# First two token tiles in two halves of the contraction, with seven base tiles instead of four

**Profile.** One profiled execution on the slowest core, in us unless ns is written; L12 is line 12 of the kernel. 1 busy time (PEld: TensorE's weight loads), 2 busy tenths in 40 slices (PEclk: granted clock), 3 DMA queues, 4 the chain that ended last, 5 costly groups with the idle time before them and its releaser, 6 DMA issues.

```text
span 1861.2 us, 28290 instructions; the slowest of 8 cores (1855.0 to 1861.2 us)
## 1 busy us (share of the span) xinstructions
PE 1824.0 (98%) x9388; PEld 834.0 (45%) x9388; DVE 1250.6 (67%) x2030; ACT 279.0 (15%) x321; POOL 392.4 (21%) x344
## 2 busy tenths in 40 slices
PE   4899999999999999999999999999999999999999
PEld 1454444444444444444444444444444444444444
DVE  3467756666767666767666767666767666767665
ACT  2444100111111111111111111111111111111110
POOL 3321521221211221211221211221211221211221
PEclk9999999999999999999999999999999999999999
DMA  9995784554445554445554445554445554445551
GB/s 146 155 179 143 207 254 145 159 161 149 133 138 168 159 161 148 134 138 168 159 161 147 135 137 168 159 160 150 133 137 169 159 160 149 134 137 169 159 159 34
DMA packets 102815, 284.58 MB, mean 153 GB/s; under 512 B 11536, under 2 KB 11920, under 8 KB 102672
## 3 DMA queue, kind: packets, MB, share of 16 engines
q1 hardware_dynamic: 53136, 193.22, 34.4%
q10 hardware_dynamic: 37296, 67.27, 11.4%
q0 software_dynamic: 12240, 22.29, 7.9%
HBM read 271.46 MB, written 33.55 MB: 164 GB/s over the span
## 4 chain that ended last, share of the span: by engine, by line
PE 94%; DMA 3%; DVE 1%; issue 1%; POOL 1%; ACT 0%; DVEq 0%; ACTq 0%; POOLq 0%
PE pb L508 45%; PE pb L529 42%; PE pb L405 3%; DMA xn<-xa 2%; PE pb L425 1%; DMA wbuf<-wbp 1%; PE pb L414 1%; PE pb L436 1%; PE pb L466 1%; PE pb L520 0%; POOL xres L1251 0%; DVE pooled L756 0%; DVE gbuf L900 0%; PE pb L486 0%; POOL gbuf L1245 0%
## 5 line engine op out<-in xcount | busy, mean ns | idle before, releaser
L508 PE MATMUL pb<-xn,wbuf 128*128 128x512 bf16 x4064 | 885.1, 379 | 0.4 <-DVE wms L746 0.3
L529 PE MATMUL pb<-xn,wbuf 128*128 128x512 bf16 x3584 | 781.4, 379 | 0.0
L508 PEld LDWEIGHTS pb<-xn,wbuf 128*128 128x128 bf16 x4064 | 394.6, 98 | 472.2 <-issue 1.8
L529 PEld LDWEIGHTS pb<-xn,wbuf 128*128 128x128 bf16 x3584 | 346.2, 98 | 416.1 <-issue 6.3
L1251 POOL TENSOR_TENSOR xres<-xres,gbuf 128x512 f32<-128x512 f32 x127 | 191.5, 1508 | 727.6 <-DVE gbuf L918 717.1
L706 DVE TENSOR_TENSOR sb<-wbuf 128x512 f32<-128x512 bf16 x224 | 207.8, 928 | 154.4 <-ACT wbuf L1148 114.4
L1245 POOL TENSOR_TENSOR gbuf<-gbuf,rbc 128x512 f32<-128x512 f32 x128 | 152.9, 1196 | 636.8 <-ACT gbuf L1171 636.7
L1171 ACT ACTIVATE gbuf<-gbuf,cst_sb 128x512 f32<-128x512 f32 x128 | 92.0, 721 | 854.9 <-DVE gbuf L904 847.3
L1148 ACT CAST wbuf<-stage 128x1024 bf16<-128x1024 f32 x112 | 116.3, 1041 | 592.8 <-issue 531.6
L709 DVE TENSOR_TENSOR sb<-sb 128x256 f32<-128x256 f32 x224 | 145.1, 648 | 23.6 <-DVE sb L706 0.5
L784 DVE TENSOR_TENSOR wbuf<-stage,texp 128x1024 bf16<-128x1024 f32 x128 | 158.0, 1238 | 1.8 <-DMA stage<-wp 1.3
(11 more groups left out here) (117 smaller groups left out, 440.9 us busy)
## 6 DMA issues: line engine op xcount, KB each, us to landing
stage<-mkp SPq DMA_DIRECT2D x128, 512.0 KB, 4.6
stage<-wp SPq DMA_DIRECT2D x128, 512.0 KB, 4.7
stage<-wbp SPq DMA_DIRECT2D x112, 512.0 KB, 4.0
xres<-xa ACTq DMA_DIRECT2D x128, 256.0 KB, 3.2
out<-xres ACTq DMA_DIRECT2D x127, 256.0 KB, 2.2
xn<-xa POOLq DMA_DIRECT2D x64, 256.0 KB, 9.6
wbuf<-wbp POOLq DMA_DIRECT2D x12, 256.0 KB, 11.3
stage<-wbp POOLq DMA_DIRECT2D x4, 256.0 KB, 9.1
```

What stands on the lines that cost most here:

```text
L508: mm = eng.matmul(bank("s", i, t)[:], w[:, kc * 128:(kc + 1) * 128], xq(t, kc), start=kc == 0, stop=kc == NK - 1)
L529: mm = eng.matmul(bank("y", i, t)[:], w[:, kc * 128:(kc + 1) * 128], xq(t, kc), start=False, stop=kc == NK - 1)
```

**Old kernel.**

- time, median of 3 runs: 1861.92 us (1861.73 to 1862.17)
- time of the profiled execution: 1862.58 us
- its span, slowest core (2): 1861.2 us; other cores 1855.0 to 1859.4 us
- granted TensorE clock, mean by core: 0.995 to 0.997
- PE busy: 1824.0 us (98%)
- VectorE (DVE) busy: 1250.6 us (67%)
- GpSimd (POOL) busy: 392.4 us (21%)
- ScalarE (ACT) busy: 279.0 us (15%)
- DMA: 284.58 MB, mean 153 GB/s

**Computes.**

```python
xn = layernorm(x)                                  # x: (2, 8192, 4096) float32
s  = xn @ (W * blockmask(mask)).T                  # 32x32 block kept if its mask sum is > 0
y  = xn @ W_base.T + b_base
z  = einsum('bth,erh->bter', xn, lora_A[active])   # 4 active experts, rank 8
alpha = softmax(log(prior + 1e-12) + (xn @ router_W.T + router_b)[..., active])
y += einsum('bteo,bte->bto', einsum('bter,eor->bteo', z, lora_B[active]) * 2.0, alpha)
x  = x + s * silu(y)
```

**Modification.** Seven base tiles (0 to 6) now take part in the start instead of four. The contraction of token tiles 0 and 1 is split into two halves of 16 chunks. The order of the loads and of TensorE is: first half of tile 0 and then of tile 1, second half of tile 0 and then of tile 1, each with tiles 0 to 6. The product of a half is copied out of its PSUM bank (`h_evac`) and added to the second half later, for tiles 0 to 3 in `y_evac` (one VectorE operation more than before), for tiles 4 to 6 in `r_evac`. The raw products of tiles 4, 5 and 6 with token tiles 0 and 1 go to HBM and come back when these feature tiles have their turn; their base phase then has two token tiles instead of four, and their base weights are loaded a second time for them. Until token tiles 2 and 3 arrive, their places in SBUF hold the half products and the base tiles 4 to 6. TensorE sums the rows of the base tiles 4 to 6 (`tile_sum`), so VectorE's `tree_wb` for them is left out. The number of 128x512 products stays the same.

```diff
+NE = NU + 3
 NR = 4
 NX = 3
 LZC = 40
...
-        put("x", 0, 4 * q + 1)
-        if j == 6:
-            put("b", 0)
+    def half(h):
+        for q in (2 * h, 2 * h + 1):
+            for i in range(NU):
+                put("wb", i, q)
+                put("x", 0, 4 * q + i)
+            if q == 0:
+                put("a")
+        for i in range(NU, NE):
+            put("wb", i, 2 * h)
+            put("wb", i, 2 * h + 1)
+        for j in range(8 * h, 8 * h + 8):
+            put("x", 1, j)
+            if j == 11:
+                put("b", 0)
+
+    half(0)
+    half(1)
     for t in (2, 3):
...
+    early = range(NU, NE)
     starts, evacs = [], []
-    for t in range(NT - 1):
-        starts += [("y", i, t) for i in range(NU)]
+    for t in (0, 1):
+        starts += [("h", i, t) for i in range(NE)]
+        evacs += [("h", i, t) for i in range(NE)]
+    starts += [("y", i, 0) for i in range(NU)] + [("r", i, 0) for i in early]
+    evacs += [("r", i, 0) for i in early] + [("y", 0, 0), ("y", 1, 0), ("y", 2, 0)]
+    evacs += [("r", 4, 1), ("y", 3, 0), ("r", 5, 1), ("r", 6, 1)]
+    starts += [("r", i, 1) for i in early] + [("y", i, 1) for i in range(NU)]
+    evacs += [("y", i, 1) for i in range(NU)]
+    starts += [("y", i, 2) for i in range(NU)]
+    evacs += [("y", i, 2) for i in range(NU)]
     starts += [("y", i, 3) for i in (3, 0, 1, 2)]
-    for t in range(NT - 1):
-        evacs += [("y", i, t) for i in range(NU)]
     for t in range(NT):
         evacs += [("s", 0, t), ("y", t, 3)]
     starts += [("s", 0, t) for t in range(NT)]
@@ -143,6 +150,7 @@
     d_rp = nc.dram_tensor("rp", [128, 512], F32, kind="ExternalInput").ap()
     d_cst = nc.dram_tensor("cst", [128, 224], F32, kind="ExternalInput").ap()
     d_sel = nc.dram_tensor("selc", [128, 59], F32, kind="ExternalInput").ap()
...
+    FIRST_SPLIT = NE + NU
     def sum_y(i):
-        return i if i < NU else 8 + 2 * (i - NU)
+        return i if i < NE else FIRST_SPLIT + NE - NU + 2 * (i - NE)
     def sum_s(i):
-        return NU + i if i < NU else 9 + 2 * (i - NU)
+        return NE + i if i < NE else FIRST_SPLIT + NE - NU + 1 + 2 * (i - NE)
+    def early_tile(i):
+        o = 3 * NK * TB + (8 + 8 * (i - NU)) * TB
+        return xn[:, o:o + D]
+
+    def part(i, t):
+        if t == 1 and i < NU:
+            return gs(i, t)
+        o = (2 * NK + 18 + 2 * i) * TB if t == 0 else (3 * NK + 2 * (i - NU)) * TB
+        return xn[:, o:o + 2 * TB].bitcast(F32)
 
...
+        for t in (0, 1):
+            for e in range(NE - NU):
+                k = t * (NE - NU) + e
+                eng.wait_ge(evac_d, evacuated("r", NU + e, t))
+                eng.dma_start(out=d_raw[t, e], in_=part(NU + e, t)).then_inc(raw_st[k], 16)
...
+            if i < NE:
+                for t in range(2):
+                    e = i - NU
+                    eng.wait_ge(raw_st[t * (NE - NU) + e], 16)
+                    eng.wait_ge(radd_d, s_idx(i - 3, t) + 1)
+                    eng.dma_start(out=gs(i, t), in_=d_raw[t, e]).then_inc(raw_ld[t], 16)
...
+        def base_pair(key, t, j):
+
+            cast_done(eng, "x", t, j)
+            for kc in (2 * j, 2 * j + 1):
+                for i in range(NU):
+                    if t == 0 and kc % 8 == 0:
+                        cast_done(eng, "wb", i, kc // 8)
+                    if kc % 16 == 0:
+                        bank_free(eng, key, i, t)
+                    mm = eng.matmul(bank(key, i, t)[:], y_tile(i)[:, kc * 128:(kc + 1) * 128],
+                                    xq(t, kc), start=kc % 16 == 0, stop=key == "h" and kc == 15)
+                    if kc == 15:
+                        mm.then_inc(h_cl, 1)
+
+        def base_rest(i):
+
+            bank_free(eng, "y", i, 1)
+            for kc in range(16, NK):
+                eng.matmul(bank("y", i, 1)[:], y_tile(i)[:, kc * 128:(kc + 1) * 128],
+                           xq(1, kc), start=kc == 16, stop=False)
+
+        def early_chunks(key, i, t, k0, k1):
+
+            for kc in range(k0, k1):
+                if t == 0 and kc % 8 == 0:
+                    cast_done(eng, "wb", i, kc // 8)
+                if kc % 2 == 0:
+                    cast_done(eng, "x", t, kc // 2)
+                if kc % 16 == 0:
+                    bank_free(eng, key, i, t)
+                mm = eng.matmul(bank(key, i, t)[:], early_tile(i)[:, kc * 128:(kc + 1) * 128],
+                                xq(t, kc), start=kc % 16 == 0, stop=kc % 16 == 15)
+                if kc % 16 == 15:
+                    mm.then_inc(h_cl if key == "h" else r_cl, 1)
...
-        for j in range(NP):
-            y_pair(0, j)
-            if j % 4 == 2:
-                if j == 2:
-                    eng.wait_ge(init_c, 16)
-                for i in range(NI):
-                    tile_sum(pb[6][:, i:i + 1], y_tile(i), 2 * j - 4, 2 * j + 4, opens=i == 0)
-            if j == 6:
+        for j in range(8):
+            base_pair("h", 0, j)
+            if j == 5:
                 cast_done(eng, "a")
+                eng.wait_ge(init_c, 16)
                 for kc in range(NK):
-                    mm = eng.matmul(pb[3 + kc // 16][:, (kc % 16) * 32:(kc % 16 + 1) * 32],
+                    mm = eng.matmul(pb[4 + kc // 16][:, (kc % 16) * 32:(kc % 16 + 1) * 32],
                                     ag[:, (kc % 8) * 128:(kc % 8 + 1) * 128],
                                     quart[:, (kc // 8) * 32:(kc // 8 + 1) * 32],
                                     start=True, stop=True)
                     if kc % 16 == 15:
...
-            if j == 8:
-                eng.wait_ge(lz_d, 9)
-                for h in range(4):
-                    mm = eng.matmul(pb[5][:, 0:8 * LZC], ones_b, lz[:, h * 8 * LZC:(h + 1) * 8 * LZC],
-                                    start=h == 0, stop=h == 3)
-                mm.then_inc(as_mm, 1)
...
-        for t in range(1, NT - 1):
...
+        eng.wait_ge(lz_d, 9)
+        early_chunks("h", 4, 0, 0, 16)
+        for h in range(4):
+            mm = eng.matmul(pb[6][:, 0:8 * LZC], ones_b, lz[:, h * 8 * LZC:(h + 1) * 8 * LZC],
+                            start=h == 0, stop=h == 3)
+        mm.then_inc(as_mm, 1)
+        early_chunks("h", 5, 0, 0, 16)
+        stat_group(0, 0)
+        stat_group(0, 1)
+        sq_sum(0, 0)
+        sq_sum(0, 1)
+        eng.wait_ge(as_d, 1)
+        early_chunks("h", 6, 0, 0, 16)
+        for j in range(8):
+            base_pair("h", 1, j)
+        for i in range(NU, NE):
+            early_chunks("h", i, 1, 0, 16)
+
+        for j in range(8, NP):
+            base_pair("y", 0, j)
+        bank_free(eng, "r", 4, 0)
+        for i in range(NU):
+            tile_sum(bank("r", 4, 0)[:, i:i + 1], y_tile(i), 0, NK, opens=i == 0)
+        stat_group(0, 2)
+        stat_group(0, 3)
+        sq_sum(0, 2)
+        sq_sum(0, 3)
+        eng.wait_ge(ws_d, NU)
+        early_chunks("r", 4, 0, 16, 32)
+        bcast_mean(0)
+        early_chunks("r", 5, 0, 16, 32)
+        bcast_rstd(0)
+        bank_free(eng, "r", 4, 1)
+        tile_sum(bank("r", 4, 1)[:, 0:1], early_tile(4), 0, NK)
+        early_chunks("r", 6, 0, 16, 24)
+        zw_rows(0)
+        early_chunks("r", 6, 0, 24, 32)
+
+        bank_free(eng, "r", 5, 1)
+        tile_sum(bank("r", 5, 1)[:, 0:1], early_tile(5), 0, NK)
+        eng.wait_ge(ws_d, 5)
+        early_chunks("r", 4, 1, 16, 24)
+        lora_start(0)
+        early_chunks("r", 4, 1, 24, 32)
+        bank_free(eng, "r", 6, 1)
+        tile_sum(bank("r", 6, 1)[:, 0:1], early_tile(6), 0, NK)
+        eng.wait_ge(ws_d, 6)
+        early_chunks("r", 5, 1, 16, 32)
+        stat_group(1, 0)
+        stat_group(1, 1)
+        sq_sum(1, 0)
+        sq_sum(1, 1)
+        eng.wait_ge(ws_d, 7)
+        early_chunks("r", 6, 1, 16, 32)
+        stat_group(1, 2)
+        stat_group(1, 3)
+        base_rest(0)
+        sq_sum(1, 2)
+        sq_sum(1, 3)
+        base_rest(1)
+        bcast_mean(1)
+        base_rest(2)
+        bcast_rstd(1)
+        base_rest(3)
+
+        for j in range(NP):
+            y_pair(2, j)
+            if j == 0:
+                zw_rows(1)
+            if j == 2:
+                lora_start(1)
+            if j >= 11:
+                y3_chunks(2, 4 * (j - 11), 4 * (j - 10))
...
+            t0 = 2 if i < NE else 0
             for t in range(NT):
-                lora(i, t, True)
-            for t in range(NT):
+                mm = lora(i, t, True, t < t0)
+                if t < t0:
+                    mm.then_inc(y_cl, 1)
+            for t in range(t0, NT):
                 y_group(i, t)
-                if t == 0:
-                    eng.wait_ge(ws_d, sum_y(i))
-                    mask_sum(i)
-                    wsum(sum_y(i), whi[:], wlo[:], 256)
+                if t == t0:
+                    if i < NE:
+                        eng.wait_ge(ws_d, sum_s(i))
+                        mask_sum(i)
+                    else:
+                        eng.wait_ge(ws_d, sum_y(i))
```

(212 more changed lines are left out.)

88 lines of the change are left out of this document (25 added, 63 removed).

**Predicted.** TensorE was taken to bound the kernel except in its first 59 us, spent waiting for loads. From 1861.92 us, some 7.5 us gained less 4.5 us of new waits gave 1858.9 us, range 1851 to 1867.

**Effect.** The edit cost 1.6% of the run time.

The changed kernel takes 1891.28 us (median of 5 runs, 1889.04 to 1893.64) against 1861.92 us before: ratio 1.0158, 95% interval 1.0146 to 1.0170, so about 29 us slower. The profiled execution took 1893.64 us, with a span of 1892.2 us on core 1 (1881.7 to 1887.5 us on the others).

What follows compares the result with a forecast made beforehand.

Steps and rivals of the forecast that it cites:

- For tiles 4 to 6 VectorE stays under TensorE's 41 us: In tiles 4 to 6 after the change, VectorE's work was claimed to stay below TensorE's 41 us.
- the 7.5 us that were forecast: Gain before give-backs: 34 us lost in the start against 38, and two later waits of 3.5 us perhaps gone.
- two later waits of 3.5 us: Two TensorE waits after the load-bound start, 3.5 us, which may go because masks come early against the products.
- the 16th load: At the start, this load lands at 36.7 us, completing four base tiles' second quarter; TensorE has lost 29.5 us.
- a slow clock: In the start, TensorE catches up at a clock between 0.74 and 1, costing another 2 us.
- the 62nd load: In the start, this load is down near 118 us, when TensorE comes to tile 1's second half.
- the 38 us lost before: Start of the old kernel: 37 us lost waiting for loads, about 1 us more until the clock has risen.
- the row sums of 2.4 us on TensorE: In the start, summing the rows of tiles 4 to 6 adds 2.4 us on TensorE.
- The waits given back in the start: Before tile 0's low-rank products, the statistics chain causes four or five waits of about 1 us, 4.5 us in all.
- The HBM trip: DMA traffic of the raw products of tiles 4 to 6 through HBM, claimed to be small.

**Why the prediction was wrong.**

The prediction was 1858.9 us, 3 us faster, with a range to 1867 us. Measured were 1891.28 us, 29 us slower.

**The main cause** is the order in tiles 4 to 6. Their base phase has two token tiles instead of four, and the mask product, the small matmul from which VectorE makes the masked weights, still stands after the first of them. From there VectorE needs 22.3 us (345.2 to 367.5 us) for mask, evacuations, four quarters of masked weights and their row sums, all in one queue and each step on the last. TensorE has one base and one masked token tile beside it, 13.9 us, and waits: 17.4 us for the weights and 4.3 us for the row sums in the three tiles on the slowest core. They take 153.7 instead of 126.0 us (median of the cores; 155.5 us on the slowest, where TensorE also takes 15.4 us for the 13.8 us of work beside the chain in tile 4, at a mean clock of 0.94). With nothing but the mask product moved two token tiles later for these three tiles, the kernel before went from 1862.4 to 1887.1 us (ratio 1.0120, 1.0067 to 1.0174). With it moved one token tile earlier, the changed kernel went from 1891.3 to 1875.1 us (ratio to before 1.0158, then 1.0061). Both are shown, not argued.

**"For tiles 4 to 6 VectorE stays under TensorE's 41 us"** is the step that failed. The sentence is true: VectorE is busy 19.7 us of the 23 us of the chain and 11.1 us of the 20 us after it, 32 us in the whole tile. But it compares amounts per tile. What was wanted was the length of the chain from the mask product to its last user against TensorE's work between the same two points. The profile of before had it: VectorE's chain ran from 302.2 to 324.4 us, and TensorE came for the row sums some 5 us later, which was the slack. The change takes two base token tiles, 13.8 us, out of just that interval. The difference, 8.8 us a tile, 26 us for three, is the measured loss within 2 us. The Trainium skill (Perfetto Trace Analysis, Optimization Strategy) says to find the gaps on the engine that one optimizes for and the semaphores and instructions that end them. The trace after agrees: its gaps in tiles 4 to 6 end on VectorE's masked weights and row sums. In the trace of before TensorE has no gap at this place; what was about to vanish was the 5 us between the end of VectorE's chain and its use.

**The start won less than the 7.5 us that were forecast** (34 us lost in it instead of 38, and two later waits of 3.5 us gone). On the slowest core its times were right: the 16th load was down at about 37.1 us against 36.7 forecast, 29.6 us were lost until then (35 products done) against 29.5, and 1.9 us went to a slow clock (13 products in 4.68 us, 0.36 us each instead of 0.216) against 2 us. (By the forecast's own 1.8 us a load the 62nd load comes at 121 us and not at 118; nothing hung on it, as this core waited for no load after the 16th.) But the 38 us lost before were those of the slowest core: it waited 30.3 us for loads in the start, the others 25.5 to 29.3 us. In the median of the cores the waits for loads fell from 26.9 to 24.7 us only, and the row sums of 2.4 us on TensorE take that back: the first masked product comes 41.6 us later for 41.5 us of moved work, and nothing is won. From the latest core of before (176.2 us) to the latest of after (216.5 us) it comes 40.3 us later, a gain of 1.2 us. A gain read off the core with the most waiting was too large for the rest.

**The waits given back in the start were overrated.** 4.5 us were forecast between the statistics and the low-rank rows. The traces have one wait of 0.6 to 2.2 us there. The half copies and the closer chain of small steps did fit.

**"The two later waits of 3.5 us may go"** held for neither in full. In the place of the 2.0 us before the last token tile of the start (1.7 us on most cores) there is a wait of 1.4 us on every core. The wait for the reduced mask, 1.5 to 1.7 us on every core before, is at most 1.1 us on seven cores, but 4.2 us on the slowest core, followed by 2.5 us of slow clock. Why that core's mask was late isn't known.

**The HBM trip** of the half products of tiles 4 to 6 was rightly called small: with the reload and its addition left out the kernel took 1887.5 us, and most of the loss was still there.

What stays open: with the mask product early 3.7 us a tile were left. Taking the matmuls on the row sums one masked token tile later as well gave 1881.3 us, with four cores at 1863 to 1870 us and the others at 1879 to 1883 us in the profiled execution, since the next tile's masks then arrived late. How much of that is the late release of the buffers and how much the DMAs that run at that time (one mask quarter took 11.9 us to land, 4.7 us is the median of that queue's mask loads in the stretch) was not told apart.

**What to carry to other kernels.**

When work is taken out of a phase, look for the chains of other engines that were hidden beside it, and compare their length with what is left between their trigger and their first user; a busy share or a sum per phase doesn't show it. Move the trigger when you move the work: one small matmul, one token tile earlier, was worth 16 us here. And before a wait is removed, look at what stands there on the other cores. In the changed kernel TensorE waited 4.3 us for the row sums on the slowest core and at most 0.7 us on six others; with the matmuls on the row sums moved one masked token tile later and nothing else, tiles 4 to 6 became only 0.3 us shorter each, VectorE waited 5.2 us a tile for the late matmul, TensorE had two new waits of some 2.5 us together at tile 7, and the time was 1893.9 us against 1891.3 us.

**What the runs showed of the hardware.**

Behind waits of 1.5 to 3 us the granted clock fell, and what this cost depended on what came next. In each of tiles 4 to 6 of the changed kernel TensorE takes the masked weights in four quarters of eight products (1.7 us of work) and waits before three of them. Busy time by stretch on core 0, tile 4, for the third and the last quarter, the row sums behind them and the 96 products of the masked phase that follow (stretch and its us; busy us and instructions of PE, PEld, DVE, ACT, POOL; granted clock, DMA share, GB/s):

```profile
351.44:353.30 1.86, 1.86 (x8) 0.68 (x8) 1.45 (x4) 0.00 (x0) 0.00 (x0) 1.00 0.43 86
356.33:359.70 3.37, 3.35 (x8) 0.93 (x8) 2.75 (x6) 0.00 (x0) 0.87 (x1) 0.54 0.51 156
359.94:380.88 20.94, 20.84 (x97) 9.41 (x101) 11.26 (x13) 4.79 (x5) 4.96 (x4) 1.00 0.70 226
```

The last eight take 3.4 us at a mean clock of 0.54 instead of 1.9 us at 1.00, behind waits of 1.5, 2.2 and 3.0 us. So it is in all three tiles on six of the eight cores (3.3 to 3.6 us); core 3, with waits of the same length, keeps the full clock there. It costs nothing in this place: TensorE would have waited for the row sums, as core 3 does (1.7 us a tile), and the time from the low-rank matmuls to the row sums is the same on all cores within 0.05 us in tile 4 (30.0 to 30.1 us). With the matmuls on the row sums moved one masked token tile later there was nothing left to wait for, and the same slow stretch cost its 1.7 us (40 products in 10.4 us instead of 8.6). It also costs where the low clock goes on behind the row sums. Core 1, tile 4, and for comparison its tile 5:

```profile
367.85:390.60 22.75, 22.75 (x100) 9.71 (x100) 11.23 (x13) 4.79 (x5) 4.96 (x4) 0.91 0.73 224
421.20:442.00 20.80, 20.80 (x102) 9.30 (x100) 11.27 (x13) 4.79 (x5) 4.95 (x4) 1.00 0.74 232
```

The same 96 products take 22.8 us with a mean clock of 0.91 and 20.8 us with 1.00. A mean between the two levels of 1.2 and 2.4 GHz is a mix of them. This happened in two of the 24 tiles (core 1, tile 4, and core 3, tile 6), some 2 us each time, so it can't be counted on in a sum either way. The Trainium skill (TensorE: Matmul & The Clock Gate, HAM oscillation) has the pattern for waits on DMA: compute pieces cut up by waits fall back to the low clock and start slow. The traces agree for waits on VectorE in six of the eight cores, and core 3 shows that it need not happen.

The other is one long load. A 512 KB mask quarter in the sync queue took 11.9 us, where 4.7 us is the median of that queue's mask loads in the stretch; two reloads of raw products were issued right behind it and four weight loads from 4 us after it on. That these are what slowed it isn't shown.
